# Single f32 products in place of three-part ones, and earlier loads, in a two-layer decoder kernel on eight cores

### What is the reference?

```python
x = ln(x + rope_attention(x, ...))            # 16 heads of 8, 4 key heads
x = ln(x + cross_attention0(x, ctx, ctx))     # 16 heads of 64, q = x Wq, k = ctx Wk, v = ctx Wv
x = ln(x + experts0(x))                       # 8 experts, gelu, the best one counts
x = ln(x + levels_attention(x))               # 16 heads of 64, hierarchical blocks of 16
x = ln(x + cross_attention1(x, ctx, boxes))   # as 0, scores plus log of a bias made of box geometry
x = ln(x + experts1(x))                       # 8 experts, relu, the best two count

# experts: every expert e is computed for every token, and gated afterwards
h = act(x @ w1[e] + b1[e])                    # w1[e]: 128 x 512
y = h @ w2[e] + b2[e]                         # w2[e]: 512 x 128
out = sum_e gate[e] * y
# box geometry: logs of clipped distances of all pairs of boxes, then sin and cos of 100 times them
```

### What does the change do?

The hidden chunks of both expert phases, the values of the levels attention and those of the second cross attention become one f32 product each. All splitting goes: the copies and subtractions for w1, for the value weights, for the context, and for the activations, with their buffers and semaphores. In the memory that this frees, the box geometry gets an array of its own (geo_mem), and w1 of both layers has a place each. So the queue of loads no longer waits for splits or for the geometry: the weights of the second cross attention (2 MB) and w1 of the second experts (2 MB) are asked for right behind the first experts' weights.

```diff
...
@@ -52,20 +51,20 @@
     (("rope", 2),),
     (("rope", 3), ("cross0", -1)),
     (("rope", 4), ("cross0", 0), ("geometry", 4)),
-    (("rope", 5), ("cross0", 1), ("geometry", 5), ("split0", 0)),
-    (("rope", 6), ("cross0", 2), ("geometry", 6), ("split0", 1)),
+    (("rope", 5), ("cross0", 1), ("geometry", 5)),
+    (("rope", 6), ("cross0", 2), ("geometry", 6)),
     (("cross0", 3), ("experts0", -1)),
-    (("experts0", 0), ("cross0", 4), ("split0", 2), ("split0", 3), ("geometry", 8)),
-    (("cross0", 5), ("experts0", 1), ("levels", -2), ("values0", 0), ("geometry", 9)),
+    (("experts0", 0), ("cross0", 4), ("geometry", 8)),
+    (("cross0", 5), ("experts0", 1), ("levels", -2), ("geometry", 9)),
     (("experts0", 2), ("levels", -1), ("cross1", -3), ("geometry", 10)),
     (("experts0", 3), ("geometry", 11), ("levels", 0)),
     (("levels", 1), ("cross1", -2)),
     (("levels", 2),),
-    (("levels", 3), ("values1", 0), ("cross1", -1)),
-    (("cross1", 0), ("levels", 4), ("split1", 0)),
-    (("cross1", 1), ("split1", 1)),
-    (("cross1", 2), ("split1", 2)),
-    (("cross1", 3), ("experts1", -1), ("split1", 3)),
+    (("levels", 3), ("cross1", -1)),
+    (("cross1", 0), ("levels", 4)),
+    (("cross1", 1),),
+    (("cross1", 2),),
+    (("cross1", 3), ("experts1", -1)),
     (("experts1", 0), ("cross1", 4)),
     (("cross1", 5), ("experts1", 1)),
     (("experts1", 2),),
@@ -98,20 +97,9 @@
 
         self.att_wo = self.sb("att_wo", [128, H * 64 // 128, D])
 
-        self.att_w = [self.sb(f"att_w{n}", [128, H * 64]) for n in "qk"]
-        with ExitStack() as first:
-
-
-            self.att_w.append(self.sb("att_wv", [128, H * 64], stack=first))
-            self.late_mem = self.sb("late_mem", [128, 4 * H * 64], stack=first)
-
-
-
-        self.wv_low = [self.sb("wv_low0", [128, H * 64], F32R)]
-        self.sb("late_wqk_place", [128, 2 * H * 64])
-        self.wv_low.append(self.sb("wv_low1", [128, H * 64], F32R))
-        self.sb("late_wo_place", [128, H * 64])
-        self.wv_high = self.sb("wv_high", [128, H * 64], F32R)
+        self.att_w = [self.sb(f"att_w{n}", [128, H * 64]) for n in "qkv"]
+        self.late_mem = self.sb("late_mem", [128, 4 * H * 64])
+        self.geo_mem = self.sb("geo_mem", [128, 4 * H * 64])
         self.late_w = [self.late_mem[:, i * H * 64:(i + 1) * H * 64] for i in range(3)]
         self.late_wo = self.late_mem[:, 3 * H * 64:4 * H * 64].rearrange("p (c n) -> p c n", n=D)
 
...
@@ -148,39 +133,6 @@
 
         self.freed[rank] = {int(name[4:]): told for name, told in of.items()}
         return self.freed, rank
-
-
-def value_weights(core, layer, old_read=()):
-
-
-
-    raw = (core.att_w[2][:, :], core.late_w[2])[layer]
-
-    def scalar(act):
-        def quarter(k, g):
-            if g == 2 * (1 - layer):
-                act.wait_ge(core.s_wv[layer], 16)
-                for read in old_read:
-                    act.wait_ge(*read)
-                act.activation(core.wv_high[:, :], raw, ACT.Copy).then_inc(core.s_wvh, 1)
-        return quarter
-
-    def gpsimd(pool):
-        def quarter(k, g):
-            if g == 2 * (1 - layer):
-                pool.wait_ge(core.s_wvh, layer + 1)
-                pool.tensor_tensor(core.wv_low[layer][:, :], raw, core.wv_high[:, :].bitcast(F32), ALU.subtract)\
-                    .then_inc(core.s_wvl, 1)
-        return quarter
-    return Phase(scalar=scalar, gpsimd=gpsimd)
-
-
-def three_products(pe, out, left, right):
-
-    (lh, ll), (rh, rl) = left, right
-    pe.matmul(out, lh, rh, start=True, stop=False)
-    pe.matmul(out, ll, rh, start=False, stop=False)
-    return pe.matmul(out, lh, rl, start=False, stop=True)
 
 
 def claim(engine, before, *banks):
@@ -215,7 +167,7 @@
         def part(n):
             nonlocal used
             used += n
-            return core.late_mem[:, used - n:used]
+            return core.geo_mem[:, used - n:used]
         self.pos = part(PB * W)
         BOXES = 2 * PB * (S + NJ)
         self.boxes = part(BOXES)
...
@@ -824,7 +776,7 @@
     ctxT = core.ctxT_mem
     wq, wk, wv = core.late_w if boxes else [t[:, :] for t in core.att_w]
     wo = core.late_wo if boxes else core.att_wo[:, :, :]
-    w_loaded = (core.late_loaded, 48) if boxes else (core.att_loaded, 64)
+    w_loaded = (core.late_loaded, 64) if boxes else (core.att_loaded, 64)
     probsT = core.ctx_mem[:, :, :, :].rearrange("p a h d -> p (a h d)").rearrange("p (h n) -> p h n", h=H)
     top = sb("top", [128, 2, HG])
     sums = sb("sums", [128, G, HG])
...
@@ -893,9 +843,7 @@
             sp.dma_start(t, source).then_inc(s_w, 16)
 
     def load_weights(sp):
-        if boxes:
-            sp.dma_start(wv, dram[w + "_wv"]).then_inc(core.s_wv[1], 16)
-        for t, n in zip((wq, wk) if boxes else (wq, wk, wv), "qkv"):
+        for t, n in zip((wq, wk, wv), "qkv"):
             sp.dma_start(t, dram[f"{w}_w{n}"]).then_inc(w_loaded[0], 16)
         sp.dma_start(wo, dram[w + "_wo"].rearrange("(c p) n -> p c n", p=128)).then_inc(w_loaded[0], 16)
 
@@ -935,11 +883,6 @@
                         c = 4 * k + cc
                         mm = pe.matmul(bank_j(b, k)[:, cc * S:(cc + 1) * S], wt[:, c * 128:(c + 1) * 128], source,
                                        start=True, stop=True)
-                elif boxes:
-                    pe.wait_ge(s_cl, 1)
-                    pe.wait_ge(core.s_wvl, 2)
-                    mm = three_products(pe, bank_j(b, k)[:, :], [t[:, c0:c0 + S] for t in c_parts],
-                                        [t[:, k * 512:(k + 1) * 512] for t in (core.wv_high, core.wv_low[1])])
                 else:
                     mm = pe.matmul(bank_j(b, k)[:, :], core.cT_all[:, c0:c0 + S], wv[:, k * 512:(k + 1) * 512],
                                    start=True, stop=True)
@@ -1264,10 +1207,6 @@
             b = B0 + k
             now, last, older = 0 <= k < NB, 0 <= k - 1 < NB, k >= 2
             if k <= -2:
-                if (k, g) == (-3, 2):
-
-                    act.wait_ge(*rest_free)
-                    act.activation(c_parts[0][:, :], core.cT_all[:, :], ACT.Copy).then_inc(s_ch, 1)
                 return
             if k == -1:
                 if g == 0:
@@ -1296,10 +1235,6 @@
 
     def gpsimd(pool):
         def quarter(k, g):
-            if (k, g) == (-3, 3):
-                pool.wait_ge(s_ch, 1)
-                pool.tensor_tensor(c_parts[1][:, :], core.cT_all[:, :], c_parts[0][:, :].bitcast(F32), ALU.subtract)\
-                    .then_inc(s_cl, 1)
             if g == 0 and k >= 2:
                 tail.rsqrt(pool, B0 + k - 2)
         return quarter
@@ -1321,16 +1256,12 @@
         self.core = core
         sb, sem = core.sb, lambda n: core.sem("experts_" + n)
 
-        self.w1 = sb("experts_w1", [128, 2, 2 * F])
-        self.w1h = sb("experts_w1_high", [128, E // 2, 2 * F], F32R)
-        self.w1l = sb("experts_w1_low", [128, E // 2, 2 * F], F32R)
+        self.w1 = sb("experts_w1", [128, 2, E, F])
         self.w2 = sb("experts_w2", [128, E, FC, D])
         self.b1 = sb("experts_b1", [128, 2, E, FC])
 
         self.b2 = sb("experts_b2", [128, E * D])
         self.order = sb("experts_order", [128, E])
-        self.xh = sb("experts_x_high", [128, 2, TB], F32R)
-        self.xl = sb("experts_x_low", [128, 2, TB], F32R)
         self.hid = sb("experts_hidden", [128, 2, FC, TB])
         self.acc = sb("experts_acc", [128, 2, HB, D])
         self.gates = sb("experts_gates", [128, 2, HB, E])
...
@@ -1380,13 +1307,9 @@
             .then_inc(self.s_b2, 16)
 
     def load_w1(self, sp, layer, pair):
-        n = E // 2 * layer + pair
-        if n >= 2:
-
-            sp.wait_ge(self.s_w1l, n - 1)
-        sp.dma_start(self.w1[:, n % 2, :].rearrange("p (e f) -> p e f", e=2),
+        sp.dma_start(self.w1[:, layer, 2 * pair:2 * pair + 2, :],
                      self.core.dram[f"f{layer}_w1"][2 * pair:2 * pair + 2].rearrange("e p f -> p e f"))\
-            .then_inc(self.s_w1[n % 2], 16)
+            .then_inc(self.s_w1[layer], 16)
 
     def load_w2(self, sp, layer):
         if layer > 0:
@@ -1397,29 +1320,6 @@
                          self.core.dram[f"f{layer}_w2"][e].rearrange("(c p) n -> p c n", p=128))\
                 .then_inc(self.s_w2, 16)
 
-    def split(self, layer):
-
-        def scalar(act):
-            def quarter(k, g):
-                n = E // 2 * layer + k
-                if g == 1:
-                    act.wait_ge(self.s_w1[n % 2], 16 * (n // 2 + 1))
-                    if layer > 0:
-
-                        act.wait_ge(self.s_h, 2 * E * HALVES * layer)
-                    act.activation(self.w1h[:, k, :], self.w1[:, n % 2, :], ACT.Copy).then_inc(self.s_w1h, 1)
-            return quarter
-
-        def gpsimd(pool):
-            def quarter(k, g):
-                n = E // 2 * layer + k
-                if g == 2:
-                    pool.wait_ge(self.s_w1h, n + 1)
```

(92 more changed lines are left out.)

### What does the profiler show before the change?

How to read it: one execution, slowest core, us unless ns; L and a number is a source line. 1 busy time by engine, 2 the same in 40 slices (tenths; PEclk the granted TensorE clock), 3 DMA queues, 4 the chain that set the end, 5 groups by cost and what they waited for, 6 DMA issues and landing times.

```text
span 404.5 us, 9322 instructions; the slowest of 8 cores (398.4 to 404.5 us)
## 1 busy us (share of the span) xinstructions
PE 356.9 (88%) x3627; PEld 311.3 (77%) x3627; DVE 287.7 (71%) x751; ACT 215.3 (53%) x573; POOL 64.8 (16%) x106
## 2 busy tenths in 40 slices
PE   6799988887779797999799898899998977999994
PEld 3356676675569796999799898788888867999994
DVE  3679657879557788977769989637677788435634
ACT  1577465675767275647714245345465564634541
POOL 0000210122004230312104042203020231000000
PEclk9999998999889999999859798879999999999999
DMA  7891000012700140000476000002940000000000
GB/s 191 275 228 29 2 0 2 0 54 64 177 2 1 27 132 1 2 2 4 175 245 157 3 2 3 1 2 59 242 103 15 2 3 0 2 2 2 14 2 13
DMA packets 20795, 22.62 MB, mean 56 GB/s; under 512 B 3216, under 2 KB 15760, under 8 KB 20752
## 3 DMA queue, kind: packets, MB, share of 16 engines
q1 hardware_dynamic: 20752, 22.03, 20.3%
HBM read 19.66 MB, written 2.36 MB: 54 GB/s over the span
## 4 chain that ended last, share of the span: by engine, by line
PE 60%; DVE 27%; ACT 6%; issue 5%; DMA 1%; POOL 0%; SPq 0%; POOLq 0%; DVEq 0%; ACTq 0%
PE bank L1483 12%; PE bank L936 5%; PE bank L981 4%; PE bank L960 3%; PE bank L1470 3%; ACT probs_mem L1251 3%; PE bank L1867 3%; PE bank L1471 3%; PE bank L1848 3%; PE bank L1472 3%; PE bank L1006 3%; PE bank L1017 2%; PE bank L991 2%; PE bank L570 2%; DVE levels_probsT L2097 2%
## 5 line engine op out<-in xcount | busy, mean ns | idle before, releaser
L1536 ACT ACTIVATE experts_hidden<-bank,experts_b 128x256 f32<-128x256 f32 x128 | 50.2, 476 | 30.3 <-PE bank L1472 29.8
L1483 PE MATMUL bank<-experts_w,experts_hidden 128*128 128x128 f32 x512 | 62.4, 276 | 1.7 <-DVE experts_acc L1627 1.5
L1483 PEld LDWEIGHTS bank<-experts_w,experts_hidden 128*128 128x128 f32 x512 | 59.5, 191 | 2.3 <-ACT experts_hidden L1536 2.2
L1627 DVE SCALAR_TENSOR_TENSOR experts_acc<-bank,experts_gates,experts_acc 128x128 f32<-128x128 f32 x64 | 19.5, 347 | 33.8 <-PE bank L1483 32.5
L1470 PE MATMUL bank<-experts_x_high,experts_w_high 128*128 128x256 f32 x128 | 38.4, 300 | 4.5 <-DVE experts_x_low L1546 2.6
L1237 ACT ACTIVATE ctx_mem<-bank 128x512 f32<-128x512 f32 x32 | 19.3, 604 | 34.9 <-PE bank L991 34.9
L1471 PE MATMUL bank<-experts_x_low,experts_w_high 128*128 128x256 f32 x128 | 35.7, 279 | 0.0
L1472 PE MATMUL bank<-experts_x_high,experts_w_low 128*128 128x256 f32 x128 | 35.7, 279 | 0.0
L1470 PEld LDWEIGHTS bank<-experts_x_high,experts_w_high 128*128 128x128 f32 x128 | 24.1, 188 | 6.1 <-issue 5.9
L1117 DVE TENSOR_REDUCE cross_top<-bank 128x4 f32<-128x512 f32 x32 | 20.5, 682 | 7.5 <-PE bank L960 7.4
L1249 ACT ACTIVATE probs_mem<-bank,cross_top 128x128 f32<-128x128 f32 x64 | 18.5, 392 | 13.1 <-DVE cross_top L1117 13.1
(11 more groups left out here) (257 smaller groups left out, 811.3 us busy)
## 6 DMA issues: line engine op xcount, KB each, us to landing
experts_w<-in_f_w SPq DMA_DIRECT2D x8, 512.0 KB, 6.8
experts_w<-in_f_w SPq DMA_DIRECT2D x16, 256.0 KB, 6.3
box_features<-late_mem SPq DMA_DIRECT2D x2, 1024.0 KB, 4.8
cross_feats<-box_features SPq DMA_DIRECT2D x16, 128.0 KB, 4.8
experts_b<-in_f_b SPq DMA_DIRECT2D x2, 512.0 KB, 8.3
att_wq<-in_x_wq SPq DMA_DIRECT2D x1, 512.0 KB, 9.0
att_wk<-in_x_wk SPq DMA_DIRECT2D x1, 512.0 KB, 9.8
att_wv<-in_x_wv SPq DMA_DIRECT2D x1, 512.0 KB, 10.5
```

The lines of the kernel that those rows point to most:

```text
L1483: mm = pe.matmul(y_half(i)[:, t * D:(t + 1) * D], self.hid[:, i % 2, c, t * S:(t + 1) * S], self.w2[:, e, c, :], start=(c == 0), stop=(c = ...
L1536: act.activation(self.hid[:, i % 2, c, :], hidden_chunk(c), func, bias=self.b1[:, layer, e, c:c + 1]).then_inc(self.s_a, 1)
```

### How long did it take before?

| what | us |
|---|---|
| median of three executions | 409.92 (406.09, 409.92 and 438.71) |
| the profiled execution | 406.3 |
| its span on the slowest core (core 3; the others 398.4 to 404.2) | 404.5 |
| TensorE busy in it | 356.9 (88%) |
| VectorE busy | 287.7 (71%) |
| ScalarE busy | 215.3 (53%) |
| GpSimd busy | 64.8 (16%) |
| first of the three products of a hidden chunk (L1470), 128, 128 x 256 | 38.4 busy, 300 ns each |
| second and third (L1471, L1472), 128 each | 35.7 busy each, 279 ns each |
| products with w2 (L1483), 512, 128 x 128, f32 | 62.4 busy, 276 ns each |
| f32 product of 512 columns (L570), 32 | 16.8 busy, 607 ns each |
| ScalarE copies of w1 to its high part (L1410), 8 | 8.5 |
| GpSimd subtractions for the low part of w1 (L1418), 8 | 19.2, 2408 ns each |

### What was predicted before the run?

TensorE was taken to set the pace where the change acts. Gains of 8, 5, 3, 4 and 1 us, together 21, less 3 for waits on VectorE, led from about 407 us to 389 us, range 381 to 398.

### Did it help?

Slower: a run takes 0.69% more time than it did.

The kernel after takes 408.34 us (median of 20 executions), the kernel before 405.44 us on the same chips; the ratio is 1.0069, with a 95% interval of 1.0051 to 1.0086. Forecast was 389 us. The change makes the kernel slower, by about 3 us: 0.7%, little, but clear of the noise.

A forecast was written before the change was run, and what follows sets the result against it.

The forecast's parts named there:

- largest term: Hidden chunks of the experts: one f32 product about 1.6 times cheaper than three f32r, 0.13 us a chunk, 0.5 us a step.
- 8 + 5 + 3: Forecast TensorE gains in us: second experts 8, first experts 5, values of both later attentions 3.
- The values: Both later attentions: 16 outputs, three products against one, about 0.2 us each, a gain of 3 us.
- 5 of 8 us for the first experts: First experts, 16 steps sharing time with both attentions, where VectorE also ends waits: 5 of 8 us gained.
- The 3 us taken off: First experts: one bank for sums and less time between them make work wait for VectorE; 3 us off the gain.
- The splitting: Its end gives 4 us from ten GpSimd subtractions and 1 us on the path from ScalarE's 14 us of copies.
- the 4 us of the prediction: Ten GpSimd subtractions that stretch VectorE's bias step and make TensorE wait: 4 us gained when they go.
- The loads: Larger early loads, 4 MB, fall where DMA queues are idle between 40 and 80 us: effect 0.
- The clock: Both expert stages: granted clock falls to 0.8 over roughly 100 us, adds 25 us, 413 us; slower given 0.02.

### Why was the prediction wrong?

**The main cause.** A hidden chunk as one f32 product is two TensorE instructions of 256 columns that follow each other every 0.216 us (eight in 1.73 us), so it costs 0.43 us; as three f32r products it is three instructions 0.12 us apart and costs 0.35 to 0.37 us (twelve in 1.48 us). TensorE thus does more, not less: a step of the experts alone goes from 3.18 to 3.52 us. With single f32 products for hidden chunks and values as the only change, the kernel before went to 412.2 us, 1.017 times its own time. With nothing split, but three f32r products for the hidden chunks, the kernel took 399.6 us, 8.8 us below the kernel after. So the longer products cost 7 us (chunks and values, with the splitting in place) to 9 us (chunks alone, without it). The rest of the change gives less than that: 6 us where the chunks are f32r (399.6 against the 405.9 us of the kernel before in the same rounds), 4 us where they are f32 (408.3 against 412.2).

**The step that failed: one f32 product was priced as one instruction.** The prediction's largest term was that an f32 chunk is 1.6 times cheaper on TensorE than its three f32r products, 0.5 us less a step. It took two rows of 512 columns, 1.02 us together, for two products, and got 0.21 to 0.22 us for one of 256 columns. The 0.42 us from one instruction to the next was right; that there are two for each product was not seen. A step became 0.34 us longer instead. With the values this made a gain of 16 us in the sum (8 + 5 + 3), where 7 to 9 us were lost. These 23 to 25 us cover the 21 us between the forecast change of -18 us and the measured one of +3. The Trainium skill, in "FP8 and Floating Point Precision", section TensorE Precision Notes, states that true FP32 takes four passes through the array; the split form has three products. The trace agrees in kind: two instructions of 0.216 us for an f32 chunk are nearly as long as four f32r ones of 0.12 us (0.43 and 0.48 us).

**It stood in the profile before.** These are two groups of its list by shape:

```profile
L1483 PE MATMUL bank<-experts_w,experts_hidden 128*128 128x128 f32 x512 | 62.4, 276 | 1.7 <-DVE experts_acc L1627 1.5 <-ACT experts_hidden L1536 0.2
...
L944 PE MATMUL bank<-att_wv,cT_all 128*128 128x512 f32 x16 | 7.5, 593 | 0.0
```

The loops call L1483 for 2 batches x 4 chunks in 32 steps, which is 256 times, and L944 for 4 batches x 2 banks, which is 8 times. The counts are 512 and 16. The f32r lines have x128 for 128 calls. The same slip is in the reading of a step's x16 as 16 products with w2; they are 8. One division of a count by the calls in the code would have turned the main term from a gain of 13 us (8 and 5) into a loss.

**The values.** They too were priced as a gain, 3 us. Two outputs of 128 x 512 took 1.48 us before and take 1.71 us after. Before:

```profile
172.49 0.48 PE L181 MATMUL bank<-wv_high,levels_xT_in_high 128*128 128x512 f32 x1
...
173.74 0.39 PE L183 MATMUL bank<-wv_low,levels_xT_in_high 128*128 128x512 f32 x1
173.97 0.28 PE L1470 MATMUL bank<-experts_x_high,experts_w_high 128*128 128x256 f32 x1
```

After:

```profile
169.31 1.88 PE L1727 MATMUL bank<-att_wv,levels_xT_in 128*128 128x512 f32 x4
171.02 1.89 PE L1366 MATMUL bank<-xT_all,experts_w 128*128 128x256 f32 x8
```

For 16 outputs that is 8 x 0.23 = 1.8 us more on TensorE. Its share in the measured time was not isolated. With the values too as three f32r products, the three shortest executions took 399.4, 400.3 and 400.8 us, no less than with the chunks alone (399.1 to 400.2), so no gain from it shows.

**How much of the longer products lies on the path.** 32 steps x 0.34 us would be 11 us. 8.8 us were measured without the splitting, and 7 with it, though there the values are longer too. The last stretch, from the last product that feeds the experts' gates on, holds nine steps, 3.1 us by this price; 36.6 us became 39.2, against 36.8 with f32r chunks. From the first hidden activation to the levels attention's first input there are nearly ten steps, 3.3 us by this price. There the f32 chunks cost 2.2 us with nothing split (40.6 against 38.4), and 1.3 us with the splitting in place (42.3 against 41.0). That slack takes up the rest fits the traces and was not isolated: from 116 to 165 us TensorE is busy for only 41.7 of the 49 us in the kernel before, and for 46.8 in the kernel after. The prediction's 5 of 8 us for the first experts had this slack in it; its sign was that of the price.

**The 3 us taken off** for TensorE waiting for VectorE's sums did not come: ahead of the products with w2 TensorE waited 1.7 us in all in the kernel before (the group L1483 above), and 0.0 us in the kernel after (L1378).

**The splitting.** The prediction gave 5 us to its end, 4 of them to VectorE being held up by GpSimd. The rest of the change, values and loads included, does give 4 to 6 us, so the size was about right. The hold-up is real in the traces. VectorE's bias step, before and after (count, duration ns min/median/max, first and last start):

```profile
L1615 DVE SCALAR_TENSOR_TENSOR experts_acc<-experts_b,experts_gates,experts_acc x56: 318/347/2468, 127.4 to 398.2; 128x128 f32<-128x128 f32 x56
```

```profile
L1498 DVE SCALAR_TENSOR_TENSOR experts_acc<-experts_b,experts_gates,experts_acc x56: 318/347/1415, 125.7 to 399.3; 128x128 f32<-128x128 f32 x56
```

Its mean fell from 452 to 383 ns. The Trainium skill, in "SBUF — State Buffer", section SBUF: two separate sides, says that the two engines share a pair of ports as an exclusive lock, held for a whole instruction; a bias step of 2.47 us under a subtraction of 2.43 us agrees with that. With ten subtractions put back into the kernel after, and nobody waiting for them, the stretch from the first hidden activation to the levels attention's first input grew by 1.2 us on all eight cores (from 40.5 to 40.6 us to 41.7 to 41.8). The whole kernel took 410.2 us, which is not distinguishable from the 408.3 us without them. So part of the splitting's cost is GpSimd's subtractions; how the 4 to 6 us divide between them, ScalarE's copies and the waits for both stays open, and so do the 4 us of the prediction.

**The loads.** That asking for them earlier costs and gives nothing was right as far as it can be measured: with all of them back at their old places the kernel took 409.9 us, 1.0106 times the kernel before (1.0026 to 1.0186), an interval that overlaps that of the kernel after (1.0051 to 1.0086).

**The clock**, named as the strongest way to the other side, was not it: its mean on the slowest core is 0.949 before and 0.946 after, and in the two expert stages 1.00 in both kernels (116 to 165 us) and 0.99 and 0.97 (from 345 us on). The way in which the time did end on the other side, that the f32 product is itself dearer than the three parts, was not among the rivals.

### What carries over to other kernels?

Before a product is priced from a row, divide the row's count by the calls in the code: here an f32 product is two instructions, and three f32r products of split parts are cheaper than one f32 product (0.35 against 0.43 us for 256 columns). Weigh against that what the splitting costs elsewhere: dropping it, values and loads included, gave 4 to 6 us here, where the f32 products took 7 to 9. A sum whose largest term rests on one price deserves a second row of the same type with another shape, and its count.

### What did the runs show of the hardware?

The instructions of an f32 product are paced at 0.216 us for 256 columns, those of f32r at 0.12 us, although the durations that the profile gives (381 and 279 ns) differ far less: instructions overlap, so a duration is not the cost.

Where a step's 0.34 us lie depends on the start that is read. The chunks take 1.73 us instead of 1.48, and from the first start of the products with w2 to the next step's first chunk it is 1.79 us (389.39 to 391.18) instead of 1.70 (388.91 to 390.61). The group with w2 itself lasts 1.95 us in both kernels. But the first f32r product of a step starts 0.20 us ahead of the second (387.43 and 387.63), while the others are 0.12 us apart, so 0.08 us of its record may belong to the group before it. Why was not tested; only the 0.34 us of the whole step are sure.
